# A graph network in one kernel: row numbers stored twice for the one-hot compare, a shorter general path, shorter score steps

**Trace summary.** How to read it: one execution, slowest core, us unless ns; L and a number is a source line. 1 busy time by engine, 2 the same in 40 slices (tenths; PEclk the granted TensorE clock), 3 DMA queues, 4 the chain that set the end, 5 groups by cost and what they waited for, 6 DMA issues and landing times. The chain is left out here.

```text
span 2448.8 us, 36792 instructions
## 1 busy us (share of the span) xinstructions
PE 2073.5 (85%) x12595; PEld 1676.3 (68%) x12596; DVE 1617.6 (66%) x3601; ACT 1193.3 (49%) x3129; POOL 774.5 (32%) x848
## 2 busy tenths in 40 slices
PE   5999999979999998887877778777777777767799
PEld 4999999944646447887766767676767676754445
DVE  4999999900000004998688989898989898973200
ACT  4999999900000004886455555454545454543300
POOL 3000000000000000000377777777777777750000
PEclk7999999989999998999899999999999998987799
DMA  4345455588787973753445454545454545440586
GB/s 104 108 148 152 126 162 157 154 296 278 269 301 226 337 247 74 131 113 63 126 139 165 140 164 140 165 139 166 138 166 139 166 138 165 140 131 28 178 302 202
DMA packets 450148, 409.17 MB, mean 167 GB/s; under 512 B 185866, under 2 KB 359796, under 8 KB 449946
## 3 DMA queue, kind: packets, MB, share of 16 engines
q1 hardware_dynamic: 406132, 298.75, 40.3%
q0 software_dynamic: 38656, 106.27, 14.8%
q10 hardware_dynamic: 5158, 1.61, 0.3%
HBM read 275.48 MB, written 110.58 MB: 158 GB/s over the span
## 5 line engine op out<-in xcount | busy, mean ns | idle before, releaser
L1637 POOL DMA_INDIRECT l_kv_rows<-rows_kv,src_i x784 | 746.5, 952 | 264.8 <-issue 216.4
L1838 PE MATMUL psum<-w_onehot,w_lo_weighted 128*128 128x225 f32 (+4 forms) x1960 | 368.2, 338 | 28.0 <-DVE w_onehot L1732 27.9
L1838 PEld LDWEIGHTS psum<-w_onehot,w_lo_weighted 128*128 128x128 f32 x1960 | 343.3, 205 | 53.3 <-DVE w_onehot L1732 46.5
L745 PE MATMUL psum<-w_onehot,w_lo_weighted 128*128 128x225 f32 (+4 forms) x1960 | 340.5, 320 | 4.5 <-DVE w_onehot L718 4.5
L1732 DVE TENSOR_SCALAR w_onehot<-psum,blk_key 128x225 f32<-128x225 f32 (+4 forms) x980 | 341.8, 394 | 0.0
L1087 PE MATMUL psum<-l_dense_in,l_h_rows 128*128 128x512 f32 (+2 forms) x870 | 340.8, 538 | 0.0
L745 PEld LDWEIGHTS psum<-w_onehot,w_lo_weighted 128*128 128x128 f32 x1960 | 320.2, 191 | 8.0 <-DVE w_onehot L718 4.6
L1673 ACT ACTIVATE w_lo_weighted<-w_lo,blk_w 128x128 f32<-128x128 bf16 x980 | 308.6, 395 | 0.0
L1822 PE MATMUL psum<-l_messages_exps,l_onehot 128*64 128x136 f32 x1568 | 205.1, 284 | 116.3 <-DVE l_messages_exps L1789 116.2
L1131 DVE TENSOR_TENSOR l_layer_out<-psum,dinv_bcast 128x512 f32<-128x512 f32 (+2 forms) x21 | 13.1, 624 | 419.3 <-PE psum L1087 396.6
L765 ACT ACTIVATE w_lo_weighted<-w_lo,blk_w 128x128 f32<-128x128 bf16 x882 | 275.2, 406 | 20.9 <-DVE w_lo L711 19.6
(11 more groups left out here) (286 smaller groups left out, 2774.8 us busy)
## 6 DMA issues: line engine op xcount, KB each, us to landing
l_dense_in<-dense_w SPq DMA_DIRECT2D x87, 1280.0 KB, 6.5
dense_w<-w_columns SPq DMA_DIRECT2D x25, 1600.0 KB, 8.6
dense_w<-w_columns SPq DMA_DIRECT2D x12, 3200.0 KB, 12.8
counts<-w_count_columns SPq DMA_DIRECT2D x25, 800.0 KB, 5.2
l_dense_in<-dense_w SPq DMA_DIRECT2D x18, 960.0 KB, 5.0
l_dense_in_early<-dense_w SPq DMA_DIRECT2D x13, 1280.0 KB, 7.2
l_kv_rows<-rows_kv,src_i POOLq DMA_INDIRECT x784
l_dense_in<-dense_w SPq DMA_DIRECT2D x17, 452.5 KB, 3.7
```

Source lines behind the costliest of these rows:

```text
L745: last = nc.tensor.matmul(A_PS[p % 2][:, j % 2, a:a + n], LW[:, k, t, :], OH[:, k, o:o + n], start=(t == 0), stop=(t == TB - 1), skip_grou ...
L1637: pool.indirect_dma_start(out=KV[:, k, t, :], out_offset=None, in_=t_kv, in_offset=bass.IndirectOffsetOnAxis(ap=srcI[:, g, t:t + 1], axis= ...
L1838: last = nc.tensor.matmul(B_PS[j % 2][:, a:a + n], BLW[:, j % SL, t, :], BOH[:, j % SL, o:o + n], start=(t == 0), stop=(t == TB - 1), skip ...
```

**Starting point.**

| | before |
|---|---|
| time, median of 3 runs | 2443.16 us (2437.85 to 2443.53) |
| profiled execution, its own time | 2450.54 us |
| its span | 2448.8 us |
| busy over the span: TensorE, VectorE, ScalarE | 2073.5, 1617.6, 1193.3 us |
| 250 to 380 us (130 us, inside `build`): TensorE, VectorE, ScalarE busy | 126.35, 128.53, 125.24 us |
| 980 to 1101 us (121 us, inside L1's score steps): TensorE, VectorE, ScalarE busy | 103.69, 119.84, 104.72 us |

**Task.**

```python
h = relu(layernorm(x)); x = x + gcn(h, edge_index, edge_weight)          # three convolutions
h = relu(layernorm(x)); x = x + attention(h, edges)                      # L1
h = relu(layernorm(x)); x = x + transformer(h, edge_weight1, edge_index) # L2
h = relu(layernorm(x)); x = x + segment_sum(h[src] * (w2 * exp(-lam * w))[:, None], dst)
# one convolution of the first layer
msg = norm[:, None] * (h @ W)[row]
out = segment_sum(msg, col, num_segments=3125) + b
# L1
logits = leaky_relu(concat([h[src], h[dst]]) @ kernel_attention, 0.2)
scores = exp(clip(logits, -2, 2)); alpha = scores / segment_sum(scores, src)[src]
out = segment_sum(h[dst] * alpha[:, None], src)
```

**Patch.** The low numbers `LO` get a last dimension of 2 and hold each number twice. In `build`, the compare goes over pairs of neighbouring elements, on all three operands (iota and `LO` are 16-bit floats, `LB` is bf16). The weighted build that runs beside L2 reads one of the two copies, and compares it with an iota in PSUM as before. The dense score steps of 13 blocks are cut to the 1589 columns that have a node, and the rest is zeroed once. In the general path of four places, two or three conditions become one, and TensorE's 25 unrolled pieces become one piece and a loop over two.

```diff
-        LO = sb("blk_src_lo", [P, TB, NBK], FP16)
+        LO = sb("blk_src_lo", [P, TB, NBK, 2], FP16)
...
-                        copy(to, ps[i % 4][:, 0:n * rows].rearrange("p (t g) -> p t g", t=n)).then_inc(done, 1)
+                        at = ps[i % 4][:, 0:n * rows].rearrange("p (t g) -> p t g", t=n)
+                        if len(to.shape) == 4:
+                            at = at[:, :, :, None].to_broadcast([P, n, rows, 2])
+                        copy(to, at).then_inc(done, 1)
...
-                            shape = [P, TB, P]
-                            V.tensor_tensor(LB[:, k, :, :], iota128[:, None, :].to_broadcast(shape),
-                                            LO[:, :, j:j + 1].to_broadcast(shape), ALU.is_equal).then_inc(s_lb, 1)
+                            shape = [P, TB, P // 2, 2]
+                            V.tensor_tensor(LB[:, k, :, :].rearrange("p t (l two) -> p t l two", two=2),
+                                            iota128.rearrange("p (l two) -> p l two", two=2)[:, None, :, :].to_broadcast(shape),
+                                            LO[:, :, j, None, :].to_broadcast(shape), ALU.is_equal).then_inc(s_lb, 1)
...
-                with pe.If(R > 1), pe.Fori(0, R - 1) as r:
...
-                        for h in range(NB):
...
-                with pe.If(R > 1):
+                with pe.If(R > 1):
+                    with pe.Fori(0, R - 1) as r:
...
+                            piece(0, n * NB + 1, n * NB + 1)
+                            with pe.Fori(0, NB // 2) as i:
+                                piece(1, n * NB + i * 2 + 2, n * NB + i * 2 + 1)
+                                piece(0, n * NB + i * 2 + 3, n * NB + i * 2 + 2)
...
+                def width(i):
+                    b, b0_, n = steps[i]
+                    return min(n * P, N - b0_ * P) if n == 13 else n * P
...
-                            q, m = i % 2, n * P
+                            q, m = i % 2, width(i)
...
+                        V.memset(SM[:, :, N - 12 * P:13 * P], 0.0).then_inc(d_zero, 1)
...
-                                            LO[:, :, j:j + 1].to_broadcast(shape), ALU.is_equal).then_inc(b_lb, 1)
+                                            LO[:, :, j, 0:1].to_broadcast(shape), ALU.is_equal).then_inc(b_lb, 1)
```

More of the change, by code:

```diff
@@ L289, in block_group @@
             def block_group(r, a, h):
-                return [r[:, h, t * P:(t + 1) * P] for t in range(TB)], HB, a[:, :, h * HB:(h + 1) * HB], TB
+                to = a[:, :, h * HB:(h + 1) * HB, :] if len(a.shape) == 4 else a[:, :, h * HB:(h + 1) * HB]
+                return [r[:, h, t * P:(t + 1) * P] for t in range(TB)], HB, to, TB
             groups = [block_group(r, a, h) for r, a in ((c_w, WC), (c_lo, LO), (c_hi, HI), (c_dl, DL), (c_w3, W3C)) for h in range(2)]
@@ L898, in sp_part @@
                                 sp.dma_start(o, i).then_inc(g_wld, 16)
[L899 to L913, removed]
+                    with sp.Fori(0, R - 1) as r:
+                        with sp.Fori(0, NG) as g:
+                            n = r * NG + g
+                            sp.wait_ge(opened, r + 1)
+                            sp.sem_inc(g_go, 1)
+                            b = sp.value_load(basei[0:1, bass.ds(g, 1)], min_val=0, max_val=LAST)
+                            sp.wait_ge(g_free, n + 1)
+                            sp.sem_inc(g_go, 1)
+                            sp.dma_start(ST[:, :, :], dense[:, :, bass.ds(b, W)]).then_inc(g_ld, 16)
+                            sp.wait_ge(f_add, n * NB + NB + 1)
+                            sp.sem_inc(g_go, 1)
+                            sp.dma_start(dense[:, :, bass.ds(b, W)], ST[:, :, :]).then_inc(g_st, 16)
+                            sp.wait_ge(g_st, n * 16 + 16)
+                            sp.sem_inc(g_free, 1)
                     if degrees:
@@ L979, in dve_part, with add @@
-                with dve.If(R > 1):
+                    with dve.Fori(0, R - 1) as r:
+                        round_setup(dve, [upd, opened], r)
+                        with dve.Fori(0, NG) as g:
+                            n = r * NG + g
+                            tiles = lambda a: a.rearrange("p g t -> p (g t)")
+                            at = bass.ds(g, 1)
+                            shape = [P, TILES, W]
+                            V.tensor_tensor(OHD[:], iota64[:, None, :].to_broadcast(shape),
+                                            tiles(relc[:, at, :])[:, :, None].to_broadcast(shape), ALU.is_equal).then_inc(f_eq, 1)
+                            dve.wait_ge(f_eq, n + 1)
+                            V.tensor_tensor(OHW[:], OHD[:], tiles(GW[:, at, :])[:, :, None].to_broadcast(shape), ALU.mult).then_inc(f_oh, 1)
+                            V.tensor_tensor(LOH[:], iota400[:, None, 0:P].to_broadcast([P, TILES, P]),
+                                            tiles(GP[:, 0, at, :])[:, :, None].to_broadcast([P, TILES, P]), ALU.is_equal).then_inc(f_oh, 1)
+                            dve.wait_ge(f_oh, n * 2 + 2)
+                            if degrees:
+                                b = dve.value_load(basei[0:1, at], min_val=0, max_val=LAST)
+                                dve.wait_ge(f_dmm, n + 1)
+                                dve.wait_ge(f_dev, n + 1)
+                                V.tensor_tensor(DINV[:, bass.ds(b, W)], DINV[:, bass.ds(b, W)], ps[0][:, 0:W], ALU.add).then_inc(f_dev, 1)
+                            def add(h):
+                                dve.wait_ge(f_mm, n * NB + h + 1)
+                                if h == 0:
+                                    dve.wait_ge(g_ld, n * 16 + 16)
+                                V.tensor_tensor(ST[:, h, :], ST[:, h, :], ps[1 + h % 2][:, 0:W], ALU.add).then_inc(f_add, 1)
+                            for h in range(NB):
+                                V.tensor_scalar(M8[:, h % 2, :], tiles(GP[:, 1, at, :]), float(h), None, ALU.is_equal).then_inc(f_m8, 1)
+                                dve.wait_ge(f_m8, n * NB + h + 1)
+                                if h >= 2:
+                                    dve.wait_ge(f_mm, n * NB + h - 1)
+                                V.tensor_tensor(OHH[:, h % 2, :, :], OHW[:], M8[:, h % 2, :, None].to_broadcast(shape), ALU.mult).then_inc(f_hh, 1)
+                                if h:
+                                    add(h - 1)
+                            add(NB - 1)
@@ L988, in pe_part @@
                 R = reg_general(pe)
-                with pe.If(R > 1), pe.Fori(0, R - 1) as r:
[L990 to L1001, removed]
-                                pe.wait_ge(f_dev, n + 2)
[L1003 to L1006, removed]
@@ L1007, in pe_part, with piece @@
-                with pe.If(R > 1):
+                with pe.If(R > 1):
+                    with pe.Fori(0, R - 1) as r:
+                        with pe.Fori(0, NG) as g:
+                            n = r * NG + g
+                            pe.wait_ge(f_oh, n * 2 + 2)
+                            if degrees:
+                                pe.wait_ge(f_dev, n + 1)
+                                for t in range(TILES):
+                                    last = nc.tensor.matmul(ps[0][:, 0:W], ones[:], OHW[:, t, :], start=(t == 0), stop=(t == TILES - 1))
+                                last.then_inc(f_dmm, 1)
+                            def piece(q, made, added):
+                                pe.wait_ge(f_hh, made)
+                                pe.wait_ge(f_add, added)
+                                for t in range(TILES):
+                                    last = nc.tensor.matmul(ps[1 + q][:, 0:W], LOH[:, t, :], OHH[:, q, t, :],
+                                                            start=(t == 0), stop=(t == TILES - 1))
+                                last.then_inc(f_mm, 1)
+                            if degrees:
+                                pe.wait_ge(f_dev, n + 2)
+                            piece(0, n * NB + 1, n * NB + 1)
+                            with pe.Fori(0, NB // 2) as i:
+                                piece(1, n * NB + i * 2 + 2, n * NB + i * 2 + 1)
+                                piece(0, n * NB + i * 2 + 3, n * NB + i * 2 + 2)
@@ L1279, in _ @@
                     def _(pe):
-                        pe.wait_ge(d_zero, 1)
+                        pe.wait_ge(d_zero, 2)
                         for b in range(8):
@@ L1349, in s_act @@
                     act.wait_ge(l1_made, 3)
[L1350 to L1365, removed]
-                            m = n * USES + u
-                            col = slice(c * SRC_CH, (c + 1) * SRC_CH)
-                            act.wait_ge(s_m[q], m + 1)
-                            if c == 0:
-                                act.wait_ge(s_st[s], 2 * n + 2)
-                            nc.scalar.activation(E1[:, q, :], A1B[:, col], ACT.Exp, bias=hwin[:, s, D + 1:D + 2]).then_inc(s_e[q], 1)
```

(268 more changed lines are left out.)

153 lines of the change are left out of this document (removed).

**Forecast.** The prediction took VectorE to bound the build, with ScalarE and TensorE close behind. Gains of 14 (build), 3.7 (score steps) and 3 us (general path) summed to 21 us: 2422 us, range 2408 to 2437.

**Effect.** New time over old: 0.9902, so faster.

The kernel takes 2419.55 us (median of 3 runs, 2413.67 to 2419.77) against 2443.16 us before; the ratio is 0.9902, with a 95% interval of 0.9881 to 0.9922. The profiled execution took 2419.77 us, its span is 2418.0 us. The profiled execution of before, with 2450.54 us, lay 7.4 us above the median of its kernel, so the two spans differ by more (30.8 us) than the times do (23.6 us).

What follows compares the result with a forecast made beforehand.

Steps and rivals of the forecast that it cites:

- VectorE set the pace of the build, and pairs double the compare's rate: Matrix build: VectorE sets the 2.13 us block; comparing stored pairs takes its compare from 0.821 to 0.49 us.
- Of VectorE's 65 us the path gets about 14, since the next engine is close: Matrix build: VectorE gains 65 us, but the path gains only 14 us until ScalarE and TensorE bind.
- The step that set the floor: Matrix build: ScalarE's 2.04 us a block binds after VectorE, which leaves the path 0.09 x 196 = 18 us.
- The 4 us for the coupling: Matrix build: the single count buffer couples ScalarE and TensorE, so 14 us is taken instead of 18.
- Fewer skipped conditions give 3 us over four places: Entry into four places with a general path, first convolution included: fewer skipped conditions shorten it, 3 us together, an estimate.
- The score steps lose 3.7 us: L1's score steps, bound by VectorE: two passes over 75 fewer columns in 24 steps give 3.7 us.
- The sum: Whole kernel: build 14, score steps 3.7 and general path 3 us give 21 us, hence 2422 us.

**Why the prediction held, and which of its steps did not.**

The main cause of the gain is the faster compare in the build. It fell from 821 to 494 ns, and the build, from its first to its last weight load, from 418.9 to 402.1 us. In a kernel with everything else of the change but one stored copy repeated, the compare took 821 ns and the build 418.0 us, and the time was 2434.5 us instead of 2419.6 us; with the pairs alone on the old kernel the build took 401.7 us and the time was 13.2 us lower than before. By the times the pairs are thus worth 13 to 15 of the 23.6 us.

Point by point:

- **VectorE set the pace of the build, and pairs double the compare's rate.** Right: 0.49 us was forecast, and 494 ns measured; 821 - 494 = 327 ns over 320 fewer steps is about 1.02 ns a step. The Trainium skill, "Vector Engine (DVE) Microarchitecture Reference", section "Performance modes — why throughput varies by op and dtype", asks for 16-bit operands that all have a step of one and more than one element in the innermost dimension. The trace agrees: an innermost run of just two elements was enough, and a repeated element in one operand (821 ns) was not.
- **Of VectorE's 65 us the path gets about 14, since the next engine is close.** The size was nearly right: 16.8 us. The step that set the floor was incomplete. The forecast took ScalarE's 2.04 us a block, from one count copy to the next, which leaves 18 us, and took off 4 us for the coupling of ScalarE and TensorE by the one count buffer; TensorE's own pace it did not work out. When five of ScalarE's nine tiles in each pair of blocks were left out, ScalarE's busy time over 130 us of the build fell from 129.99 to 90.41 us, and the build only from 402.1 to 399.8 us. So TensorE by itself is a floor: a new block every 1.96 us plus the matmuls that sum the node degrees, in the changed kernel 402.1/196 = 2.05 us on average. That it lies within 0.01 us of ScalarE's figure was luck for the sum. ScalarE's own floor, 196 x 2.04 = 399.8 us, is no lower, and as no kernel with less work for TensorE was run, it stays open whether ScalarE alone would hold the build too. The 4 us for the coupling were too much: about 1 us of the 18 was lost, and TensorE's waits for the count copy fell from 8.0 us before to 0.2 us.
- **Fewer skipped conditions give 3 us over four places.** Mis-sized, and the reason was wrong. At the first convolution alone, TensorE's idle time fell from 16.2 to 9.9 us, and from the build's last weight load to the first of the stream `l_dense_in` of the convolutions it was 24.0 us instead of 29.5 us, 5.5 us less. With the 25 pieces of skipped code written out again but the conditions still merged, the idle time was 16.0 us. The written-out code is what it hangs on. The three other places gave next to nothing: from the last score pass to the first step of L2, where one of them lies, it took 19.4 us before and 19.1 us after, and from the last weight load of the second build to the first of the last layer's main loop, where the two others lie, 103.3 and 102.5 us. In the idle stretch ahead of the first convolution three loads of instructions start in each of the three kernels with the written-out code, and none in the three with the short code. The Trainium skill, "Runtime: NRT & Kernel Launch", section "Instruction fetch mechanics", says that a taken branch to a target outside the instructions at hand has to fetch the target first. The trace agrees with that, as far as these loads go; that TensorE's extra 6 us are the wait for them was not measured.
- **The score steps lose 3.7 us.** Right: 4.1 us, with the passes at 1816 instead of 1891 ns; with the pairs alone, and so with the steps at their old width, the first passes spread over 183.9 us as before (183.8 us).
- **The sum.** 16.8 + 5.5 + 4.1 = 26.4 us, of which 1.7 us was lost again between the convolutions and the score steps (33.0 us before, 34.7 us after; the four other kernels took 33.0, 33.1 or 34.7 us there, whatever they changed); that leaves 24.7 us, against 23.6 us by the medians. The forecast of 21 us came near, with the build set 2.8 us and the general path 2.5 us too low. In the trace the stage of the second build, whose instructions were hardly touched, is also 4.3 us shorter (987.8 to 983.5 us). The four other kernels, all with the doubled storage, took 981.8 to 984.3 us there. The one trace of before comes from an execution 7.4 us above its median, so whether this is a gain stays open; the sum doesn't need it.

**What to carry to other kernels.**

When a 16-bit compare of two tensors repeats one value over many elements, store that value twice and let the innermost dimension be the stored pair: it costs a second copy of a small table and here took 40% off the operation. Before counting on it, look for the next engine a few per cent behind: here VectorE saved 64 us and the build got 17 of them. Don't name that next engine by its busy share when two are full; take work from each in turn and see whether the other's count in a fixed stretch moves.

**What the runs showed that was not expected.**

- Code that is never executed cost time: with 25 written-out pieces behind a false condition TensorE idled 16.0 to 16.3 us ahead of the first convolution, with one piece and a loop over two 9.5 to 9.9 us.
- Relieving a full engine can be worth almost nothing: in the changed build ScalarE was busy for 129.99 of 130 us, and when its work was cut to 90.41 us TensorE got through 986 matmuls instead of 985, as TensorE was full as well (130.00 us).
